# Building edge matrices on one core: GpSimd waits for finished stores in TensorE's place, and SyncE loads its ring places without a bounds check

**Profiler page.** How to read it: one execution, slowest core, us unless ns; L and a number is a source line. 1 busy time by engine, 2 the same in 40 slices (tenths; PEclk the granted TensorE clock), 3 DMA queues, 4 the chain that set the end, 5 groups by cost and what they waited for, 6 DMA issues and landing times. The chain is left out here.

```text
span 5879.4 us, 116170 instructions
## 1 busy us (share of the span) xinstructions
PE 5022.1 (85%) x23687; PEld 3698.4 (63%) x23692; DVE 4202.1 (71%) x17416; ACT 3387.7 (58%) x12576; POOL 3555.5 (60%) x3831
## 2 busy tenths in 40 slices
PE   1888877667989999999869999999758888888799
PEld 1454444445856666666536666666547777777688
DVE  7888877665047888888678888888667777777611
ACT  1577765552027777777537777777546666666510
POOL 2466665555627777777507777777417777777300
PEclk7989988888989999999989999999979999999899
DMA  2022223226844444444714444444714434444854
GB/s 66 14 53 80 80 82 88 79 82 212 309 165 110 112 111 111 111 111 111 86 42 111 111 111 111 111 111 111 73 56 108 109 106 109 108 109 108 98 148 115
DMA packets 386131, 623.04 MB, mean 106 GB/s; under 512 B 107773, under 2 KB 290114, under 8 KB 379124
## 3 DMA queue, kind: packets, MB, share of 16 engines
q0 software_dynamic: 141424, 373.32, 27.5%
q1 hardware_dynamic: 244100, 243.21, 13.4%
HBM read 513.68 MB, written 102.53 MB: 105 GB/s over the span
## 5 line engine op out<-in xcount | busy, mean ns | idle before, releaser
L1104 POOL DMA_INDIRECT gath<-table,slots x906 | 867.4, 957 | 531.0 <-issue 262.6
L1104 POOL DMA_INDIRECT h<-table,slots x900 | 865.8, 962 | 276.3 <-issue 266.0
L1243 PE MATMUL psum<-xr 128*128 x2408 | 990.5, 493 | 37.7 <-issue 37.6
L835 DVE SCALAR_TENSOR_TENSOR xr<-xr,gath,psum 128x259 f32<-128x259 f32 x1440 | 688.9, 478 | 269.6 <-PE psum L819 232.8
L819 PE MATMUL psum<-zs,strip 128*128 128x259 f32 x1440 | 493.0, 495 | 294.0 <-DMA pairs<-xr 192.1
L1128 DVE SCALAR_TENSOR_TENSOR zs<-zs,mean 128x256 f32<-128x256 f32 x1806 | 673.4, 422 | 0.0
L1304 POOL DMA_INDIRECT gath<-table,slots x453 | 440.6, 973 | 302.3 <-SPq L175 160.8
L819 PEld LDWEIGHTS psum<-zs,strip 128*128 128x128 f32 x1440 | 327.4, 245 | 458.8 <-issue 335.7
L1222 ACT ACTIVATE prob<-xr,ex 128x128 f32<-128x128 f32 x1806 | 588.2, 393 | 0.0
L772 ACT ACTIVATE xr<-irow,gath 128x128 f32<-128x128 f32 x1440 | 457.2, 388 | 148.6 <-PEq L178 122.6
L1304 POOL DMA_INDIRECT h<-table,slots x450 | 428.2, 951 | 143.1 <-issue 134.0
(11 more groups left out here) (339 smaller groups left out, 11974.9 us busy)
## 6 DMA issues: line engine op xcount, KB each, us to landing
pairs<-xr SPq DMA_DIRECT2D x640, 115.5 KB
xr<-pairs SPq DMA_DIRECT2D x13, 1716.0 KB
gath<-table,slots POOLq DMA_INDIRECT x1359
h<-table,slots POOLq DMA_INDIRECT x1350
xr<-pairs SPq DMA_DIRECT2D x25, 832.0 KB
acc<-pairs SPq DMA_DIRECT2D x12, 1716.0 KB
xr<-pairs SPq DMA_DIRECT2D x13, 1584.0 KB
xr<-pairs SPq DMA_DIRECT2D x25, 768.0 KB
```

The costliest lines, as they stand in the source:

```text
L835: nc.vector.scalar_tensor_tensor(kept[:, u, 0:EXTRA + 3], kept[:, (u - 1) % HELD, 0:EXTRA + 3], t["same"][:, g:g + 1], m.ps[u % 4][:, 0:EX ...
L1104: pool.indirect_dma_start(m.gath[t % RG][:, k, :], None, table, bass.IndirectOffsetOnAxis(m.src[:, t * S + k:t * S + k + 1], 0)).then_inc( ...
L1243: nc.tensor.matmul(zb[q][:, k0:k0 + n, :], m.hot[t % RG], mid(blk(m.xr, b, 0, D), n), start=True, stop=False)
```

**Timings so far.**

| What | Before |
|---|---|
| Time, median of 3 runs | 5880.56 us (5879.82 to 5886.97) |
| The profiled execution: time, span | 5881.19 us, 5879.4 us |
| First and last matmul of the stage (L819) | start at 196.7 and 1391.8 us |
| L819 matmuls in 300 to 450 us (two to a step) | 406 |
| The same in 600 to 800, 800 to 1000, 1000 to 1200 us | 516, 459, 436 |
| The same in 1200 to 1300 us | 192 |
| VectorE busy in 600 to 800, 1200 to 1300 us | 166.8 of 200, 62.7 of 100 us |
| GpSimd busy in 600 to 800, 1200 to 1300 us | 134.7 of 200, 52.0 of 100 us |
| VectorE, one add (L835) and one pick (L830) | 478 ns, 346 ns (the pick in 7 steps of 8) |

**Reference program.**

```python
h = relu(layernorm(x))
x = x + segment_sum(edge_weight[:, None] * h[src], dst)      # layer 0: dense matrix of weights
x = x + gatv2_twice(relu(layernorm(x)), edge_index, edge_attr_2, ...)
x = x + gat(relu(layernorm(x)), edge_index, ...)
deg = zeros(n).at[src].add(1.0); dinv = deg ** -0.5          # layer 3: dense matrix of edge counts
msg = h[dst_sl] * (dinv[src_sl] * dinv[dst_sl])[:, None]
x = x + relu(segment_sum(msg, src_sl) @ W.T + b)
```

**Modification.** GpSimd loads the eight counts per turn of 32 steps, with their bounds check, and waits on the four semaphores before the group of steps that needs the room; TensorE's loop has neither any more. On SyncE the bounds check of the 16 ring places per turn is dropped; the 16 step numbers keep theirs. Nothing that is computed changes. A new semaphore `allowed` is counted up after GpSimd's waits, and nothing waits on it.

```diff
@@ SyncE
             def stores_of(first, n, turn):
-                got = []
-                for r, (least, most) in enumerate(((1, STEPS), (0, HELD - 1))):
-                    _, values = nc.values_load_multi_w_load_instructions(
-                        t["stores"][r][:, bass.ds(first, n)], engines=[mybir.EngineType.SP], min_val=least, max_val=most)
-                    got.append(values)
-                return list(zip(*got))
+                _, steps = nc.values_load_multi_w_load_instructions(
+                    t["stores"][0][:, bass.ds(first, n)], engines=[mybir.EngineType.SP], min_val=1, max_val=STEPS)
+                _, places = nc.values_load_multi_w_load_instructions(
+                    t["stores"][1][:, bass.ds(first, n)], engines=[mybir.EngineType.SP], min_val=0, max_val=HELD - 1,
+                    skip_runtime_bounds_check_because="a place of the ring is below its length")
+                return list(zip(steps, places))
@@ GpSimd
+            def room_of(first, n, turn):
+                got = [None] * n
+                if turn:
+                    _, values = nc.values_load_multi_w_load_instructions(
+                        flat(t["room_needed"][:, bass.ds(turn * (SU // PAUSE), SU // PAUSE), :]),
+                        engines=[mybir.EngineType.Pool], min_val=32, max_val=32 * (NSUB // 4 + 1))
+                    for k in range(SU // PAUSE):
+                        got[k * PAUSE // 4] = values[4 * k:4 * k + 4]
+                return got
+
             def weigh(t4, u, turn, of):
                 q = u % 4
+                if of is not None:
+                    for k in range(4):
+                        pool.wait_ge(stored[k], of[k])
+                    pool.sem_inc(allowed, 1)
                 pool.wait_ge(placed, t4 + 1)
...
-            straight([(0, weigh), (0, gather_slots)], None, STEPS // 4, SU // 4)
+            straight([(0, weigh), (0, gather_slots)], room_of, STEPS // 4, SU // 4)
@@ TensorE
-            def room_of(first, n, turn):
-                got = [None] * n
-                if not isinstance(turn, int):
-                    _, values = nc.values_load_multi_w_load_instructions(
-                        flat(t["room_needed"][:, bass.ds(turn * (SU // PAUSE), SU // PAUSE), :]),
-                        engines=[mybir.EngineType.PE], min_val=32, max_val=32 * (NSUB // 4 + 1))
-                    for k in range(SU // PAUSE):
-                        got[k * PAUSE // 4] = values[4 * k:4 * k + 4]
-                return got
-
             def multiply(t4, u, turn, of):
-                if of is not None:
-                    for q in range(4):
-                        pe.wait_ge(stored[q], of[q])
                 pe.wait_ge(carried, t4 + 1)
...
-            pipelined(pe, [(0, multiply)], room_of, STEPS // 4, SU // 4)
+            pipelined(pe, [(0, multiply)], None, STEPS // 4, SU // 4)
```

More of the change, by code:

```diff
@@ L707, in build_matrices @@
         stored, cleared, numbered = st.sems("stored", 4), st.sem("cleared"), st.sem("numbered")
-        rows_read, runs_read = st.sem("rows_read"), st.sem("runs_read")
+        rows_read, runs_read, allowed = st.sem("rows_read"), st.sem("runs_read"), st.sem("allowed")
         rows = [(t[:, :], a[k].partition_broadcast(P)) for k, t in m.bc.items()]
```

**Estimate beforehand.** VectorE's steps early and SyncE's stores late were taken to bound the 1195 us stage; the dearer of both summed to about 1050 us, 150 less, and a third off that gave 5780 us, 8 times in 10 between 5730 and 5835.

**Effect.** Run time went down by 2.9%.

| What | Before | After |
|---|---|---|
| Time, median of 8 runs each | 5881.48 us | 5710.73 us (5706.66 to 5717.45) |
| Ratio to before | | 0.9709 (95% interval 0.9698 to 0.9720) |
| The profiled execution: time, span | 5881.19, 5879.4 us | 5714.48, 5712.2 us |
| The stage, first to last matmul start | 196.7 to 1391.8, 1195.1 us | 196.6 to 1220.3, 1023.7 us |
| Matmuls of the stage in 300 to 450, 1000 to 1200 us | 406, 436 | 464, 490 |

The kernel is 171 us faster, and the stage alone is 171.4 us shorter: nothing is given back behind it.

The account below looks back on a forecast made before the run.

Parts of the forecast that it names:

- two limits: In the stage, a sub-row costs the dearer of SyncE's store, 1.62 to 1.39 us, and its steps, 0.75 to 0.68 us.
- SyncE's pause: Between sets of 16 stores on SyncE, halving the checked values cuts 10.9 us to some 7.3 us.
- a third taken off: Cut from the 150 us gain: GpSimd's wait precedes 1.2 us of work, losing its lead over TensorE, up to 88 times.
- The prediction's own sum: Over the stage, the dearer of store and steps sums to about 1050 us, 150 less.
- GpSimd's loads: On GpSimd, 3.4 us of loads make a turn 21.5 us, 0.67 us a step, just above VectorE.
- The way to slower: GpSimd's loads and four waits cost 8 us or more a turn; stage 1240 us, kernel 5925 us; chance of slower 0.05.

**Why the time fell by more than was predicted.**

The prediction was 5780 us, 8 times in 10 between 5730 and 5835 us; measured were 5710.73, 171 us less than before.

**What was right: two limits, and both lowered.** The prediction took a sub-row as the dearer of a store on SyncE and its steps. The main cause of the 171 us is what this gives. SyncE's pause between 16 stores fell from 10.9 to 6.7 us, because 16 values a set are loaded without a check; with this part of the change alone, TensorE still loading and waiting, the stage was 97.8 us shorter and the kernel 1.79% faster, 105 us. On top of it TensorE's stop of 3.4 us at the head of each turn of 32 steps went: with that load put back, unused, the changed kernel took 0.9825 of the time before instead of 0.9709, 68 us more. Together they took the stage from 1195.1 to 1023.7 us.

**Why each part is worth more beside the other.** Unchecked ring places alone shortened the stage by 97.8 us, the loads and waits moved to GpSimd alone by 25.9, both by 171.4, which is 47.7 more than their sum. (By the medians of the kernels it is some 32 us more: 171 against 105 and 34.) SyncE's queue shows why. Its waits for finished steps, from the first step of the stage on (us, times, longest), are before, with the ring places unchecked alone, with the move to GpSimd alone, and after:

```profile
SPq L735 <- DVE xr L835: 156.5, 73, 15.9
SPq L735 <- DVE xr L835: 221.7, 158, 19.9
SPq L735 <- DVE xr L836: 126.2, 71, 15.9
SPq L735 <- DVE xr L836: 147.9, 93, 19.9
```

What is left of the four stages without these waits is 1038.6, 875.6, 1043.0 and 875.8 us: SyncE's own work, which takes one value with 32 checks a set and another with 16. The dropped checks took 163 us off it; where the steps stayed as slow as before, 65 of them came back as waiting (221.7 less 156.5). Faster steps can only take from that waiting: 30 us with the slow SyncE, 74 with the fast one.

A sum over 640 sub-rows, each the dearer of s and r × (1 + 0.625 / √y), y being the place of the sub-row from 0 to 1, is 1195 us with the s = 1.615 and r = 0.748 us of the profile before and 1014 us with the 1.355 and 0.646 of after; measured were 1195.1 and 1023.7. (The bracket is the steps of a sub-row: 80 / √y edges, 128 to a step, and one for the sub-row's edge. With the prediction's 1.62 and 0.75 us it gives 1198 us, where the prediction has 1203.) The same sum gives 54 us for the move to GpSimd alone, where 25.9 were measured. It leaves SyncE 108 us of waiting in that kernel, and the trace has 126.2. Why it is off there stays open. GpSimd's 1.2 us of work behind its waits for stores can be only a part: 29 of its 40 such waits lie behind 700 us, where SyncE waits for no step, and the other 11 come to 13 us at the most, an estimate.

**What was wrong: a third taken off.** The prediction's own sum was 150 us; it then took off 50 for a wait that lies ahead of GpSimd's work and takes away its lead, and so came to 5780 us with 5730 as the low end. This step failed. Steps that are late cost the stage only where SyncE waits for them. After the change 25 of GpSimd's 37 waits for stores, 122.5 of 139.6 us, lie behind 700 us, and there SyncE waits for no step. In the whole stage it waits 147.9 us, and the sum, which has no such discount, leaves it 147. The stage is 10 us longer than the 1014 us of the sum, not 50. The kernel with unchecked ring places and the waits on TensorE and the changed kernel with TensorE's loads put back have their waits in different places and are level, at 0.9821 and 0.9825 of the time before; in both TensorE has its gap of over 3 us, which can hide such a delay. The discount had no row behind it.

**What was mis-sized: GpSimd's loads.** Without the discount the prediction would have been 5730 us, still above the 5711 measured. It was assumed that eight checked values cost GpSimd the 3.4 us that they cost TensorE, which would put it at 0.67 us a step, just above VectorE; with a margin the sum used 0.68. Measured were 0.646 us a step in the early turns, VectorE's pace. The load and its checks take 2.4 us of GpSimd's sequencer, which runs them while the engine works off what it has been handed, and the gaps at the head of a turn, 0.46 and 0.82 us, end on ScalarE. Loading and checking twice made the stage only 5.0 us longer. In the sum, 0.646 instead of 0.68 us is worth 23 us. SyncE's pause was taken as 7.3 us and is 6.7, a store 1.36 us instead of 1.39, and that is worth 15.

**The way to slower.** The prediction's strongest way to a slower kernel needed 8 us or more of loads and waits a turn on GpSimd. With the loads doubled the gap there was 2.8 us.

The Trainium skill, Perfetto Trace Analysis, "DMA Instruction — HWDGE (DVE, Sync)", says that the window reported for such a DMA begins when its semaphores are satisfied. SyncE's wait for a step stands here in an instruction of its own ahead of the DMA, and its rows behave alike: all 640 last 17 ns, though SyncE waited 147.9 us in them. A wait of SyncE shows only as the space between two rows.

**What to carry to other kernels.**

A queue that only issues DMAs can set the pace while no busy share shows it: take the period of its issues, pauses for register loads included, and set it beside the period of the engines that feed it. Where such a queue waits for nothing, a faster engine ahead of it gives nothing. A bounds check that a table's construction makes needless is worth dropping where the loads stand in such a period, and loads that remain are cheapest on an engine that has work queued to cover them, as GpSimd had here. When two limits alternate along a stage, sum the dearer of them piece by piece, and don't discount that sum for an effect that no row shows.

**What the runs showed of the hardware.**

- A bounds check of one loaded value is two instructions of the sequencer: 0.25 us from one check to the next on SyncE, 0.28 on TensorE, 0.22 on GpSimd. The loads themselves, with the durations in ns as shortest, median and longest, are 1.22 and 0.98 us on SyncE for 16 values, and for eight values on TensorE before and on GpSimd after:

```profile
L799 PEldq TENSOR_LOAD <-gath x44: 587/592/908, 217.1 to 1351.1; - x44
L755 POOLq TENSOR_LOAD <-gath x44: 567/577/837, 211.5 to 1183.3; - x44
```

  One load and eight checks take 2.9 us on TensorE; the rest of its gap of 3.4 us is the loop's branch and the semaphore instructions around them. The Trainium skill, DMA: Bandwidth & Descriptors, "Latency and other measured facts", puts the floor of a tensor load at about 600 ns; the medians of 592 and 577 ns agree with that.
- The same load and checks left TensorE idle for 3.4 us, and GpSimd not at all that shows: its sequencer ran them while a copy, a multiplication and an indirect DMA of 1.01 us, handed over before, were under way. A second set behind the first found nothing left to hide behind and left GpSimd 2.8 us idle. The Trainium skill, Perfetto Trace Analysis, "Sequencer Loop", says that a sequencer pushes engine instructions into a queue and carries out control instructions itself, and GpSimd's rows agree with that.
- In 300 to 450 us the granted clock in the record was 0.90 before, 0.92 in the changed kernel with TensorE's loads put back, and 1.00 after: lower where TensorE stopped at each turn. It had no cost of its own here: the turn before, 23.9 us, is the turn after, 20.7, and the gap of some 3.4 us, less 0.2.
